# Second norm on GpSimd, the list of units beside the first units, first factors on VectorE, an MLP product in fp32r parts

### What does this kernel compute?

```python
x = x + layernorm(attn(layernorm(x)))
x = x + layernorm(ffn(layernorm(x)))

def attn(x):                                   # 16 heads of 16
    xn = layernorm(x, ln1_g, ln1_b)
    q, k = l2norm(xn @ Wq), l2norm(xn @ Wk)    # by head, then rope
    v = xn @ Wv
    clock = softplus(xn @ clock_w + clock_b)
    gcp = exp(clip(cumsum(-softplus(xn @ gate_w + gate_b)), -60, 50))
    p = xn @ p_w + p_b
    p_exp = exp(p - max(p, tokens)) * clock
    q = q * gcp / (cumsum(p_exp) + 1e-8)
    k = k / (gcp + 1e-8) * p_exp
    x1 = causal_softmax(q @ k.T / 4) @ v @ out_w + out_b + x
    h = layernorm(x1, ln2_g, ln2_b)
    return x1 + gelu(h @ mlp_w1 + mlp_b1) @ mlp_w2 + mlp_b2   # 256 -> 1024 -> 256

def ffn(x):                                    # 32 experts of 128, 6 per token, and a shared one of 256
    rw = softmax(x @ router_weight.T)
    combine = weights of the top 6 of rw + e_score_bias, made to sum to 1
    return sum over experts of combine * (silu(gate) * up) @ down + shared(x)
```

### Which lines change?

In the projection the second norm's statistics are no longer taken: GpSimd computes its factor from the variance of the first norm and multiplies. The turning back of the preceding chunk is split into two halves and the clock, the gate products come before the clock products, the root for q and k comes ahead of the clock copies, and values are written two tiles to a bank. In attention the second factor of chunk 0 is made on VectorE, part of its stores are issued by ScalarE, and the loads of chunk 1 wait for the first score. In the MLP the first product is made of three fp32r products; ScalarE and GpSimd split its input, ScalarE and VectorE its weights, and the turning of the next input stands between the halves of the second product. The list is made inside the expert phase, around the first unit, and the first 8 units are the first half of the shared expert, written without being added. The output loads two chunks at a time.

```diff
 # projection, DVE: norm of x0 dropped; POOL
+            def roots(c):
+                pool.wait_ge(s_var, c + 1)
...
+                g.tensor_tensor(var2[:, :], mv[:, :, 1], rstd[:, :], ALU.mult).then_inc(s_var2, 1)
...
+                g.tensor_tensor(var2[:, :], var2[:, :], rstd[:, :], ALU.mult).then_inc(s_var2, 1)
...
+                g.tensor_tensor(veps[:, :], var2[:, :], epst[:, :], ALU.add).then_inc(s_veps2, 1)
...
+                g.tensor_tensor(rstd2[:, :], veps[:, :], neghalf[:, :], ALU.pow).then_inc(s_rstd2, 1)
+            def second_norm(c):
+                pool.wait_ge(s_x0, c + 1)
...
+                g.tensor_tensor(xn[:, :, :], x0[:, :, :],
+                                rstd2[:, :].rearrange("p (t a) -> p t a", a=1).to_broadcast([P, TPC, D]),
+                                ALU.mult).then_inc(s_xn, 1)
 # projection, PE body
+                if before:
+                    turn_back(c - 1, 0)
+                for m in range(KT):
+                    features(KT + m, m * P)
                 for i in range(2):
...
-                for m in range(KT):
-                    features(2 + KT + m, m * P)
                 if before:
-                    turn_back(c - 1)
...
+                    turn_back(c - 1, 1)
+                for i in range(TPC // VTILES):
...
+                if before:
+                    turn_clock(c - 1)
                 if after:
                     turn_in(c + 1)
 # attention, POOL
+            pool.wait_ge(s_st, 1)
+            for m in range(KT):
                 parts(0, m)
 # attention, ACT
+                if m == 0:
+                    act.wait_ge(s_high, 1)
+                    for r in HIGH[0]:
+                        act.dma_start(rows_out[0, r, m, 0], high[m][:, 0, :].bitcast(F32)).then_inc(s_rows0[m], 16)
 # attention, DVE
+            def first_factor(m):
+                dve.wait_ge(s_rec, m + 1)
+                dve.wait_ge(s_scaled, m + 1)
+                v.tensor_tensor(fac[:, 1, :], rec[m][:, :], pcs8[m][:, :], ALU.mult).then_inc(s_fac, 1)
+                dve.wait_ge(s_rge, 2 * m + 2)
...
             inverse(0, 0)
+            first_factor(0)
+            scale(0, 0)
             sums(0, 1)
+            first_low(0)
             divisors(0, 1)
-            scale(0, 0)
-            first_low(0)
             inverse(0, 1)
+            first_factor(1)
 # MLP, POOL
+            def low_in(c):
+                pool.wait_ge(s_tinh, c + 1)
+                g.tensor_tensor(tinl[:, :, :], turned_in[:, :, :], tinh[:, :, :].bitcast(F32), ALU.subtract).then_inc(s_tinl, 1)
 # MLP, ACT
+                s.activation(tinh[:, :, :], turned_in[:, :, :], ACT.Copy).then_inc(s_tinh, 1)
...
+            s.activation(w1h[:, :, :], w1[:, :, :], ACT.Copy).then_inc(s_w1, 1)
 # MLP, PE
                     for k in range(KT):
-                        ins = t_.matmul(ps_h[:, f % 2, :], w1[:, k, f * P:(f + 1) * P], turned_in[:, k, :],
-                                        start=(k == 0), stop=(k == KT - 1))
+                        for i, (w, x) in enumerate(((w1h, tinh), (w1l, tinh), (w1h, tinl))):
+                            ins = t_.matmul(ps_h[:, f % 2, :], w[:, k, col], x[:, k, :],
+                                            start=(k == 0 and i == 0), stop=(k == KT - 1 and i == 2))
...
-                second_product(c)
+                second_product(c, 0)
+                if c + 1 < NCH:
+                    turn_norm(c + 1)
+                second_product(c, 1)
                 if c >= 1:
                     count(c - 1)
-                if c + 1 < NCH:
-                    turn_norm(c + 1)
 # MLP, DVE
+            v.tensor_tensor(w1l[:, :, :], w1[:, :, :], w1h[:, :, :].bitcast(F32), ALU.subtract).then_inc(s_w1, 1)
 # experts, PE (the functions hold the matmuls of the former list phase)
+            rank_units()
             rounds(pe, step, lambda n: down(n - 1, ROUND - 1))
...
+                if isinstance(u, int) and u == 0:
+                    list_units()
+                else:
                     down(u - 1, (i - 1) % ROUND)
 # experts, DVE
+                if isinstance(u, int) and u == 0:
+                    write_list()
+                else:
                     add_up(u - 1, (i - 1) % ROUND)
...
-            v.memset(y[:, :, :], 0.0).then_inc(s_zero, 1)
...
+                if isinstance(u, int):
+                    dve.wait_ge(s_dn, u + 1)
+                    for t in range(TPC):
+                        ins = v.tensor_scalar(y[:, c * TPC + t, :], ps_y[b][:, t, :],
+                                              comb[:, e, c * TPC + t:c * TPC + t + 1], None, ALU.mult)
 # output, SP
             for c in range(NCH):
-                sp.dma_start(x2[:, c, :, :], x2_dram[c]).then_inc(s_in[c], 16)
+                if c >= LOADS:
+                    sp.wait_ge(s_in[c % LOADS], 16 * (c // LOADS))
+                sp.dma_start(x2[:, c, :, :], x2_dram[c]).then_inc(s_in[c % LOADS], 16)
```

More of the change, by code:

```diff
@@ L133, in project_phase @@
         s_rstd = sem("p1_rstd")
+        s_var2 = sem("p1_var2")
+        s_veps2 = sem("p1_veps2")
+        s_rstd2 = sem("p1_rstd2")
         s_x0 = sem("p1_x0")
@@ L379, in turned_in, with turned_back @@
                 ins.then_inc(s_xnt, 1)
-            def turned_back(c):
-                act.wait_ge(s_qktout, 16 * c)
-                for t in range(TPC):
+            def turned_back(c, part):
+                if part == 0:
+                    act.wait_ge(s_qktout, 16 * c)
+                for t in range(2 * part, 2 * part + 2):
                     act.wait_ge(s_rt, BACK * c + t + 1)
@@ L467, in turn_in, with turn_back @@
                 ins.then_inc(s_xt, 1)
[L469 to L473, removed]
+            def turn_back(c, part):
+                if part == 0:
+                    pe.wait_ge(s_qkt, BACK * c)
+                    pe.wait_ge(s_qkr, c + 1)
+                for t in range(2 * part, 2 * part + 2):
                     if t >= 2:
@@ L510, in body @@
                     ins.then_inc(s_qk, 1)
+                if before:
+                    turn_back(c - 1, 0)
+                for m in range(KT):
+                    features(KT + m, m * P)
                 for i in range(2):
-                    out = bank(c, KT + i)
+                    out = bank(c, 2 * KT + i)
+                    m_.matmul(out[:, 0:2 * H], ones[0:1, 0:P], clockb[0:1, :].rearrange("p (t h) -> p t h", t=1).to_broadcast([1, 2, H]),
+                              start=True, stop=False, skip_group_check=True)
                     for t in range(2):
@@ L515, in body @@
                         for k in range(KT):
-                            m_.matmul(out[:, t * H:(t + 1) * H], xnt[:, k, tok], wc[:, k, :], start=(k == 0), stop=False)
-                        ins = m_.matmul(out[:, t * H:(t + 1) * H], ones[0:1, 0:P], clockb[0:1, :], start=False, stop=True)
+                            ins = m_.matmul(out[:, t * H:(t + 1) * H], xnt[:, k, tok], wc[:, k, :], start=False,
+                                            stop=(k == KT - 1), skip_group_check=True)
                     ins.then_inc(s_w, 1)
-                for m in range(KT):
-                    features(2 + KT + m, m * P)
                 if before:
-                    turn_back(c - 1)
[L523 to L527, removed]
+                    turn_back(c - 1, 1)
+                for i in range(TPC // VTILES):
+                    out = bank(c, 2 + 2 * KT + i)
+                    for t in range(VTILES):
+                        tok = slice((i * VTILES + t) * P, (i * VTILES + t + 1) * P)
+                        for k in range(KT):
+                            ins = m_.matmul(out[:, t * D:(t + 1) * D], xnt[:, k, tok], wv[:, k, :], start=(k == 0),
+                                            stop=(k == KT - 1))
                     ins.then_inc(s_w, 1)
+                if before:
+                    turn_clock(c - 1)
                 if after:
@@ L533, in _ @@
             chunks(pe, body)
-            turn_back(NCH - 1)
+            turn_back(NCH - 1, 0)
+            turn_back(NCH - 1, 1)
+            turn_clock(NCH - 1)
 def attention_phase(nc, a, keep):
@@ L688, in store_first @@
                 sp.wait_ge(s_high, m + 1)
-                for w in range(2):
+                for w in range(2) if m else (1,):
                     for r in HIGH[w]:
@@ L738, in factors @@
                     pool.wait_ge(s_full, u)
-                g_.tensor_tensor(fac[:, 0, :], unit[m][:, GATE, :], rec[m][:, :], ALU.mult).then_inc(s_rge, 1)
+                g_.tensor_tensor(fac[:, 0, :], unit[m][:, GATE, :], rec[m][:, :], ALU.mult).then_inc(s_rge, 1 if c else 2)
+                if c == 0:
+                    return
                 pool.wait_ge(s_rge, 2 * u + 1)
@@ L1183, in _ @@
                 second_bias(c)
+                low_in(c)
             for c in range(NCH):
@@ L1205, in copy_norm @@
                 act.wait_ge(s_t2, c + 1)
+                if c >= 1:
+                    act.wait_ge(s_tinl, c)
```

(132 more changed lines are left out.)

217 lines of the change are left out of this document (80 added, 137 removed).

### What does the profiler show before the change?

One profiled execution on the slowest core, in us unless ns is written; L12 is line 12 of the kernel. 1 busy time (PEld: TensorE's weight loads), 2 busy tenths in 40 slices (PEclk: granted clock), 3 DMA queues, 4 the chain that ended last, 5 costly groups with the idle time before them and its releaser, 6 DMA issues. The chain is left out here.

```text
span 2394.8 us, 36822 instructions
## 1 busy us (share of the span) xinstructions
PE 2054.6 (86%) x11830; PEld 1107.1 (46%) x11831; DVE 1151.2 (48%) x2166; ACT 1502.5 (63%) x1917; POOL 824.0 (34%) x654
## 2 busy tenths in 40 slices
PE   4766732689999999999999995999985999999993
PEld 2444421223232322222222222667563888888882
DVE  5887755776534324123211111366654555555556
ACT  2455432489999999999999993222321444444444
POOL 2342322443312111101100001243323777777774
PEclk9888865699999999999999997999996999999996
DMA  3243445766664445424332213112102333333234
GB/s 85 70 103 85 111 115 153 170 182 152 162 149 110 101 110 126 113 70 103 83 79 65 71 40 102 44 48 67 36 27 65 92 92 92 92 92 92 92 92 153
DMA packets 132063, 232.65 MB, mean 97 GB/s; under 512 B 27378, under 2 KB 51186, under 8 KB 131955
## 3 DMA queue, kind: packets, MB, share of 16 engines
q1 hardware_dynamic: 108626, 174.01, 27.6%
q0 software_dynamic: 19104, 48.81, 8.0%
q10 hardware_dynamic: 4224, 8.39, 0.9%
HBM read 164.01 MB, written 67.11 MB: 97 GB/s over the span
## 5 line engine op out<-in xcount | busy, mean ns | idle before, releaser
L813 ACT ACTIVATE ex<-ps_s 128x1024 f32<-128x1024 f32 (+3 forms) x1152 | 984.7, 1128 | 85.5 <-DVE ps_s L917 79.1
L831 PE MATMUL ps_s<-qs,ks 48*128 48x512 f32 (+3 forms) x2304 | 503.9, 481 | 108.0 <-DMA ks<-rows_scratch 55.0
L846 PE MATMUL ps_o<-ex,vx 128*32 128x512 f32 (+3 forms) x4608 | 587.1, 582 | 0.4 <-ACT ex L813 0.4
L831 PEld LDWEIGHTS ps_s<-qs,ks 48*128 48x128 f32 x2304 | 216.0, 188 | 676.4 <-ACT ex L813 487.7
L917 DVE TENSOR_TENSOR ps_s<-ps_s,causal 128x256 f32<-128x256 f32 x256 | 101.8, 429 | 644.2 <-PE ps_s L831 644.2
L1713 DVE SCALAR_TENSOR_TENSOR y<-ps_yy,comb,y 128x256 f32 x480 | 199.2, 478 | 153.0 <-issue 149.3
L1645 POOL TENSOR_TENSOR wl<-raw,wh 128x768 fp32r<-128x768 f32 x122 | 226.1, 1853 | 25.0 <-ACT wh L1620 25.0
L1651 POOL TENSOR_TENSOR hlo<-hh,hhi 128x512 fp32r<-128x512 f32 x120 | 156.5, 1304 | 142.7 <-ACT hhi L1631 142.7
L1627 ACT ACTIVATE sg<-ps_g 128x512 f32<-128x512 f32 x120 | 71.9, 599 | 184.8 <-PE ps_u L1665 184.8
L846 PEld LDWEIGHTS ps_o<-ex,vx 128*32 128x32 f32 x4608 | 91.7, 109 | 136.5 <-issue 120.7
L1665 PE MATMUL ps_yy<-wh,hhi 128*128 128x256 f32 x480 | 136.4, 284 | 4.9 <-issue 4.5
(11 more groups left out here) (201 smaller groups left out, 2995.1 us busy)
## 6 DMA issues: line engine op xcount, KB each, us to landing
ks<-rows_scratch SPq DMA_DIRECT2D x288, 192.0 KB, 3.8
raw<-in_experts_w SPq DMA_DIRECT2D x122, 384.0 KB, 3.0
unit_in<-unit_scratch POOLq DMA_DIRECT2D x14, 1280.0 KB, 13.3
rows_scratch<-high POOLq DMA_DIRECT2D x56, 256.0 KB, 6.0
qs<-rows_scratch SPq DMA_DIRECT2D x64, 192.0 KB, 4.0
unit_scratch<-qkt ACTq DMA_DIRECT2D x8, 1024.0 KB, 4.2
att_scratch<-att_out SPq DMA_DIRECT2D x32, 256.0 KB, 3.9
rows_scratch<-low POOLq DMA_DIRECT2D x28, 256.0 KB, 6.5
```

The costliest lines, as they stand in the source:

```text
L813: s.activation(ex[step % ERING][:, 2 * p:2 * p + 2, off:], ps_s[u % SRING][:, :, off:], ACT.Exp, scale=DH ** -0.5 / QSCALE).then_inc(s_ex, 1)
L831: ins = t_.matmul(ps_s[u % SRING][:, i, off:], ks[s % KRING][lo:lo + SROWS, p, j * P:(j + 1) * P], qs[n % 2][lo:lo + SROWS, p, off:], star ...
L846: ins = t_.matmul(ps_o[n % 2][h * VW:(h + 1) * VW, off:], vx[:, kb, head, :], ex[step % ERING][:, h, off:], start=opens(step), stop=closes ...
```

### How long did it take before?

| | |
|---|---|
| time, median of 3 runs | 2394.78 us (2394.2 to 2396.65) |
| profiled execution | 2396.89 us, span 2394.8 us, mean granted clock 0.927 |
| projection | up to about 336 us |
| attention, from its first load to its last store | 345 to 1462 us, first score at 390.4 us |
| MLP and router | 1464 to 1818 us |
| list of units | 1819 to 1830 us |
| experts and output | from 1831 us; no TensorE work in the last 40 us |

### What happened to the run time?

New time over old: 0.9687, so faster.

| | before | changed |
|---|---|---|
| time, median (runs) | 2395.72 us (4) | 2320.14 us (4), 2318.84 to 2323.68 |
| ratio of changed to before | | 0.9687, interval 0.9671 to 0.9702 |
| profiled execution | 2396.89 us, span 2394.8 | 2318.84 us, span 2316.6 |
| mean granted clock | 0.927 | 0.934 |

A forecast was written before the change was run, and what follows sets the result against it. No single engine was taken to bound the kernel; each part of the change meets another limit. Projection 28, attention 8, MLP 15 and list 7 sum to 58 us less, so 2337 us, range 2312 to 2362.

The forecast's parts named there:

- the limit named for the projection before the change: Projection: the ring through TensorE and ScalarE, not VectorE, sets the 37.5 us chunk; the turning back waits 8.95 us.
- the projection's term: Projection: turned tiles and value products pass ScalarE's chain, saving 4 us a chunk, 28 us over seven chunks.
- VectorE as the next limit: Projection: VectorE, busy about 29 us, loses a 3.3 us norm and 1.4 us wait, then limits the chunk near 33 us.
- Attention, 8 us less: Attention: the first score comes about 13 us sooner, chunk 1's late load gives 5 back.
- The 5 us that the late load was to give back: Attention: chunk 1's load, issued only after the first score, comes late and costs 5 us.
- The MLP, 15 us less: MLP: fp32r products and a hidden wait save 2.3 us a chunk, 18 us, less 3 for splitting the input.
- The 3 us forecast for splitting the first input: MLP start: splitting the input adds 3 us.
- The forecast wait ahead of the router's turn: MLP: TensorE arrives after 13 us, the norm ends after 16; some 2.7 us a chunk return as a wait.
- The list, 7 us less: Expert phase: without a separate list phase the first expert matmul starts some 10 us sooner, less 3.6 us of list matmuls.
- The 3.6 us of list matmuls: Expert phase: list matmuls back in TensorE's queue cost 3.6 us of the list's gain.
- The output's paired loads: Output: loading in pairs changes nothing.
- The strongest way to the other side: Projection, MLP: GpSimd's work stretches VectorE 4 us a chunk, attention's chunk 1 starts 10 late; near 2405 us; slower: 0.04.

### Why was the prediction right on the whole, and which term was mis-sized?

The forecast was 2337 us, from 58 us less; measured are 2320.14 us, 75.6 less than before (ratio 0.9687), inside the range of 2312 to 2362. The direction was right, and so was the limit named for the projection before the change. By the trace 20 us more were gained than forecast: the projection's term was too small by 14 us and the list's by 5.

**The main cause of the outcome is the new order of TensorE's and ScalarE's work in the projection.** A chunk's length there is set by a ring: a chain of work through TensorE and ScalarE that ends where the same work of the next chunk can begin. The new order lets TensorE turn (transpose) two tiles and make the value products while ScalarE is busy with its table loads. With the second norm put back on VectorE and only the order kept, attention started at 313.32 us, against 345.26 before and 303.14 with both: 31.9 us of the whole gain. With the order put back and the norm left on GpSimd it started at 338.74 us. The order was put back as a whole; what each of its four parts (turning in halves, gates before clocks, the root earlier, values two tiles to a bank) is worth is not shown. The reason was told ahead: a ring in which TensorE waits 8.95 us for ScalarE's chain through three table loads, while VectorE is busy but not in the way. Without the norm VectorE only waited longer for ScalarE's root (6.35 us instead of 1.70 to 1.83), and the chunk stayed at 37.25 us.

**The step that missed: 28 us for the projection, as 4 us a chunk over seven chunks.** It measured 42.1. Two things are missing from that term. A chunk fell from 37.26 to 32.05 us, by 5.2 and not 4: the order is worth 4.4 and the norm, once the order has brought VectorE's chain level with the ring, another 0.8. And the term counted chunks and left out the start, where the first product came 5.9 us earlier with the norm on GpSimd, in either order (27.7 to 21.8 us). Seven chunks of 5.2 and 5.9 at the start make 42.4.

The 5.9 us are not the length of a norm. Before, GpSimd filled a 128x4096 tile with ones from 14.71 us on, for 6.96 us, and the second norm's subtraction on VectorE beside it took 7.98 us, where it takes 1.38 in later chunks; TensorE's first turn waited for it until 22.93 us. With the norm on GpSimd the fill comes behind it, and TensorE began at 16.99 us, with the constants. The subtraction lost 6.6 us beside the fill, enough for the whole 5.9. That is read from the traces (with the norm put back on VectorE it took 7.98 us again); no run moved the fill by itself.

**VectorE as the next limit once it has lost the norm, near 33 us: this step missed.** With the norm still on VectorE and the new order its chain is the limit, at 33.3 us a chunk. In the change itself, without the norm, it still waits 2.61 us a chunk for the root, and each of TensorE's waits in a chunk (3.34, 1.30 and 1.77 us in the one shown) ends with a copy by ScalarE: by the trace the ring through ScalarE still holds the chunk, at 32.05 us on the average. That the forecast chunk of 33 came near this is luck in part.

**Attention, 8 us less: 7.0 measured.** The first score came 9.2 us sooner, not 13. Issuing the load of chunk 1 early again cost 6.1 us of that, so the larger part is that the stores and the reloads of the first rows are left alone on the queues; the factor on VectorE and the earlier stores share the other 3.1, and no run took them apart. The 5 us that the late load was to give back are not there: from the first score to the end the changed kernel took 2.2 us more than before, and with the early load it took no less. The changed kernel and its five variants lie between 1075.9 and 1078.6 us in this stretch, the single profile of before at 1073.6. The late load is not what the difference comes from; its cause stays open.

**The MLP, 15 us less: 17.2 measured, and the wait that was to take part back was there.** A chunk fell from 37.76 to 35.37 us, 2.4 for the forecast 2.3. That they agree is luck: the forecast took 4.4 us from a chunk and gave 2.7 back, which makes 1.7 and not 2.3, and what was given back was less than forecast. The 3 us forecast for splitting the first input came to 0.8: the first product stood 30.36 us behind the MLP's first load, for 29.53 before. The forecast wait ahead of the router's turn, 2.7 us, measured 1.83: the norm ended 16 us behind the second product, as forecast, but TensorE came after 14.2 us and not 13. Ahead of that it waits 0.76 us (0.40 before) on the first GELU behind a table load. The cause of the wait is shown: with GpSimd's add moved off the norm, the norm took 1.46 us instead of 4.24, the wait went, and the kernel took 2310.78 us. Hence the fp32r products gave little where they stand. With fp32 products again a chunk took 36.00 us, so the fp32r products bring 0.6 us a chunk, and without the wait they bring 2.4 (33.58). The turning between the halves of the second product, with ScalarE's copies that follow it, brought most of the MLP's gain, 13.7 of 17.2 us by that run; the wait of 1.54 us that it was to hide is most of the 1.8 us that a chunk lost by it.

The Trainium skill, in "SBUF — State Buffer", "Who interferes with whom", says that VectorE and GpSimd share one pair of ports as an exclusive lock, that a tensor_scalar can take it, and that a VectorE instruction with one SBUF input outside the two-port modes does not contend. The trace agrees on both counts: beside the same 2.4 us add the norm's tensor_scalar went from 1.4 to 4.24 us (and beside the fill of 6.96 us to 7.98), and the norm's statistics, with one input, took 1.41 us as they do alone.

**The list, 7 us less: 11.8 measured.** The first expert matmul came 11.6 us sooner, for the forecast 10. The 3.6 us of list matmuls were to be paid back; they took 1.89 us at the full clock, and from the first expert matmul to the output both kernels need the same (526.13 and 525.90 us). The forecast's 10 less 3.6 is also 6.4 and not 7. Before, TensorE's first two units stood 0.40 and 0.20 us behind GpSimd, and the unit that ran while the clock was low took longer; the list's matmuls stand in that slack. That last reading is argued from the two traces, no run took it apart.

**The output's paired loads: nothing, as forecast** (31.13 and 31.07 us).

**The strongest way to the other side, GpSimd's new work stretching VectorE by 4 us a chunk, did not come.** Beside GpSimd's second norm VectorE's sum of squares took 2.29 us (2.28 before). The scan of the gates, now beside GpSimd's rotation, took 2.92 us for 2.46, and one product of the router beside the input split 1.33 for 0.29; no wait of TensorE ends with either. Nor was attention's second chunk 10 us late: all of attention behind its first score took 2.2 us more.

### What carries over to other kernels?

In a pipelined loop find the ring that sets the period before pricing what leaves an engine: VectorE had 29 us of work in 37 and a norm taken off it was worth nothing a chunk, while an order that lets independent products pass a waiting engine was worth 4.4 us. The last iteration can show it before anything is built: the kernel before has no further norm to do there, and VectorE only waited longer, 6.35 us, with TensorE's wait unchanged at 8.94. Once the order is changed the same norm is worth 0.8 us a chunk. Price the first iteration by itself, and look at what runs beside it only there: a fill of 6.96 us on GpSimd made 7.98 us of a subtraction of 1.38. A faster product moves an engine's arrival forward, so look at what it arrives at: here a GpSimd add beside a VectorE norm took back three quarters of the gain and cost nothing to move.

### What did the runs show of the hardware that was not expected?

TensorE's clock follows its idle time with a delay, and what stands there pays. Busy time and granted clock of the changed kernel over one projection chunk (PEclk in parts of 2.4 GHz):

```profile
198.00:206.00 8.00, 7.83 (x46) 6.23 (x44) 5.17 (x6) 6.81 (x9) 1.08 (x1) 1.00 0.00 0
206.00:209.00 3.00, 0.00 (x0) 0.00 (x0) 3.00 (x3) 2.97 (x4) 3.00 (x4) 1.00 0.45 175
209.00:212.80 3.80, 2.33 (x12) 1.84 (x12) 3.23 (x4) 2.02 (x5) 3.80 (x3) 0.75 0.58 225
212.80:215.00 2.20, 0.43 (x3) 0.19 (x2) 2.17 (x2) 1.45 (x2) 2.20 (x3) 0.50 0.99 182
215.00:220.00 5.00, 5.00 (x9) 2.22 (x10) 4.90 (x6) 0.71 (x2) 1.83 (x1) 0.73 0.92 135
```

Columns: stretch, its length, busy us and count of PE, PEld, DVE, ACT and POOL, the granted clock, the DMA share, GB/s. TensorE is idle from 206 to 209, at the full level; the clock falls to 1.2 GHz behind it and is still there when the next chunk's products begin, so that the first eight took 5.1 to 6.7 us in the seven later chunks, against 3.69 to 3.70 in the kernel before. There the long wait came earlier in the chunk, and the low level fell on the turning back (1.97 us for eight, now 1.07) and the values (5.00 us, now 3.62):

```profile
193.00:203.00 10.00, 1.31 (x10) 0.80 (x7) 7.20 (x10) 9.41 (x10) 3.15 (x3) 0.77 0.14 52
203.00:206.00 3.00, 2.75 (x13) 2.29 (x14) 2.09 (x2) 1.88 (x4) 3.00 (x4) 0.50 0.00 0
206.00:211.00 5.00, 5.00 (x20) 4.10 (x19) 4.78 (x4) 1.74 (x4) 5.00 (x4) 0.73 0.78 236
```

So shorter waits did not free the chunk of the low level; they moved it onto the gate-width products, where it costs 1.4 to 3.0 us a chunk, about what the turning back and the values no longer pay (2.3 us). Chunks differ with it: the two from 115.91 and 214.81 us on, where the eight products took 5.1 us, lasted 31.4 us, and those from 147.30 and 180.93 us on, where they took 6.5 and 6.7, lasted 33.6 and 33.9.
